# A decoder kernel on eight cores: the variance's constant moves to VectorE, the feed-forward and a causal tail are reordered, and products with zeros are put into six gaps

## The chip, the cores and the metric

The kernel runs on the 8 cores of one Trainium2 chip. Each core computes its own part of the output and no core waits for another. The metric is the device time of the slowest core in microseconds (us), as the median over several executions; lower is better. Within a core, TensorE (PE, with its weight loads shown as PEld) multiplies and transposes, VectorE (DVE), ScalarE (ACT) and GpSimd (POOL) compute on vectors, and SyncE (SP) issues transfers. TensorE's clock has two levels, 1.2 and 2.4 GHz; the trace gives the granted clock as a share of 2.4 GHz.

## The reference

Two decoder layers over x of 4 sequences x 256 tokens x 256 channels, with a layer normalisation after each of six blocks. Cut to what matters here:

```python
def _layernorm(x, axis=-1, eps=1e-05):
    m = jnp.mean(x, axis=axis, keepdims=True)
    v = jnp.var(x, axis=axis, keepdims=True)
    return (x - m) / jnp.sqrt(v + eps)

# layer 0, feed-forward: Hadamard turn, 8-bit activations, ternary weights
def act_quant(x):
    scale = 127.0 / jnp.clip(jnp.max(jnp.abs(x), axis=-1, keepdims=True), EPS)
    q = jnp.clip(jnp.round(x * scale), -128.0, 127.0) / scale
    ...
def h_bitlinear(x, w):
    xq = act_quant(fwht(x))
    wq = weight_quant(w)
    return jnp.einsum('bsh,oh->bso', xq, wq)
gate = h_bitlinear(hidden_states, w_gate)
up = h_bitlinear(hidden_states, w_up)
return h_bitlinear(jax.nn.silu(gate) * up, w_down)

x = _layernorm(x + _L0_attn_ref(...))    # 32 heads, decay bias
x = _layernorm(x + _L0_xattn_ref(...))   # top-76 mask of a graph
x = _layernorm(x + _L0_ffn_ref(...))
x = _layernorm(x + _L1_attn_ref(...))    # causal, 16 heads, latent keys and values
x = _layernorm(x + _L1_xattn_ref(...))   # 32 query heads on 8 key heads
x = _layernorm(x + _L1_ffn_ref(...))     # 8 experts, top 2
```

## The kernel before

Each core owns half of the tokens of one sequence: in layer 0 it computes all 256 tokens (two tiles of 128, numbered 0 and 1 by `a` or `i`), from the causal attention on its own 128. Every engine has one list of instructions, written out by hand in the order in which it runs them; semaphores tie the lists together. So the order on an engine is the order of the calls at the end of each `tensor`, `scalar`, `gpsimd` and `vector` function. `link` makes VectorE or GpSimd wait for its own instruction before the next one reads the result.

The stages in time on core 3: the first attention and the graph block up to 38 us, the feed-forward up to about 69 us, the causal attention up to 101, the cross-attention up to 125 and the experts up to 141.

A normalisation is in three parts. `norm_stats` (VectorE) forms mean and variance into `AG` (L160, L163). `norm_root` (GpSimd) adds the constant to the variance (L174) and raises it to the power -1/2 (L175). `norm_apply` (VectorE, L181) subtracts and multiplies. There are eight such roots on a core.

In the feed-forward, `quantise(a)` finds the largest magnitude of each turned token and from it two scales, `s[:, 3]` for the rounding on ScalarE (`rounded`) and `s[:, 4]` for the `Silu` on ScalarE (`gate`). `ternary_gate`, `ternary_up` and `ternary_down` round the weights, half by half (L1055; outputs TGT, TUT and TDT). `gate_up(a, half)` is the product with them on TensorE, `hidden(a, half)` multiplies gate by up on VectorE (L1017), `sums(a, level)` and the `butterflies` on GpSimd (L814) are the first levels of the 1024-wide Hadamard turn, `turn_hidden`, `rotate_hidden` and `turn_hidden_rounded` are its rest and the transposes on TensorE, `quantise_hidden(a)` is the second scale chain, and `down(a)` (L615) the last product.

Behind it, TensorE transposes the context's slots (L1136) and ScalarE copies them (L1313). `turn(i)` transposes the tokens (L1144), `latents(i)` is L1150 and `keys` L1165; `first_pass` (L1182) ends that stretch. At the end of the causal attention, `turn_values(pair)` transposes the weighed values (L1280), VectorE divides by the sums (L1397, L1398), `turn_back(pair)` transposes again (L1285), ScalarE copies (L1351) and `project(pair)` is the output product (L1289).

`warm_up(M, at, n)` issues n products of a 128x128 and a 128x512 tile that hold zeros (WARM), into a bank of PSUM that nobody reads; there are 58 of them in this kernel beyond the first twelve.

Of the kernel before, what the change touches and what calls it, by code (L numbers as in the profile page):

```python
# [294 lines left out]
def layer0(M):  # L295
# [525 lines left out]
    def gpsimd(pool):  # L821
# [58 lines left out]

        norm_root(M, pool, t, [0], stats, 1, rooted)
        norm_root(M, pool, t, [0], stats, 2, rooted, eps=GAM[:, 4:5])
        norm_root(M, pool, t, [1], stats, 3, rooted)

        norm_root(M, pool, t, [1], stats, 4, rooted, eps=GAM[:, 4:5])
# [29 lines left out]
        for a in range(TPS):  # L915
            norm_root(M, pool, t, [a], stats, 2 * TPS + a + 1, rooted)

    def vector(dve):
# [53 lines left out]
        def with_graph(i):  # L972
# [50 lines left out]
        def quantise_hidden(a):  # L1023
# [790 lines left out]
```

## Time and profile before

| | before |
|---|---|
| time, median of 3 runs | 144.94 us (144.93 to 145.34) |
| the profiled execution | 144.74 us |
| its span on the slowest core, core 3 | 143.0 us |
| spans of the other seven cores | 139.8 to 140.8 us |
| chain that ended last, by engine | PE 54%, DVE 22%, ACT 13%, issue 6%, POOL 3% |
| busy on core 3 | PE 119.4, DVE 89.9, ACT 71.0, POOL 46.8 us |

The profiled execution's own time is 1.74 us above its longest span: that is what lies around the span. The chain is followed back from the last instruction; "issue" in it is time in which an engine waited for nothing that the profile shows. Busy shares are averages over stages with different limits, and matmul ends are modelled.

### The profile page before, as it was taken

The page shows a single profiled execution, that of the slowest core. Times are in us where ns is not written, and L with a number is a line of the kernel's source. Part 1 is how long each engine was busy: PE and PEld are TensorE (multiplying, and loading weights), DVE is VectorE, ACT ScalarE, POOL GpSimd, SP SyncE. Part 2 cuts the span into 40 slices and gives each one's busy share as a digit, 9 for nine tenths or more (in the row PEclk, how much of TensorE's full clock was granted, in tenths as well). Part 3 has the DMA queues.
Part 4 walks back from the last instruction along what each step waited for, and adds up shares of the span by engine and source line. Part 5 has one row for each costly group of instructions (what it writes and reads, how often), then busy time and mean ns, then how long its engine had stood idle before and what let it go on. Part 6 is the DMA issues. An engine that isn't in the chain of part 4 may idle for free.

```text
span 143.0 us, 2604 instructions; the slowest of 8 cores (139.8 to 143.0 us)
## 1 busy us (share of the span) xinstructions
PE 119.4 (83%) x1005; PEld 71.9 (50%) x1005; DVE 89.9 (63%) x233; ACT 71.0 (50%) x120; POOL 46.8 (33%) x94
## 2 busy tenths in 40 slices
PE   6998998897969577985589999889769978999960
PEld 2464545484536226774466856744435533453640
DVE  0039999977979789999530177224898620756531
ACT  3034999867987593165524313610257776023410
POOL 6034899942540187850260000003830000110002
PEclk9999999999999999999955999999999999999999
DMA  3999989998000000000000000000000000000001
GB/s 91 249 307 316 322 304 320 284 325 321 39 0 5 0 2 0 0 0 0 0 5 0 0 0 5 0 0 7 0 0 0 5 0 0 0 5 0 0 0 37
DMA packets 2972, 10.54 MB, mean 74 GB/s; under 512 B 592, under 2 KB 1168, under 8 KB 2320
## 3 DMA queue, kind: packets, MB, share of 16 engines
q1 hardware_dynamic: 2816, 9.85, 21.7%
q10 hardware_dynamic: 144, 0.52, 1.4%
q8 instruction: 8, 0.13, 0.4%
q14 instruction: 4, 0.03, 0.1%
HBM read 10.24 MB, written 0.13 MB: 73 GB/s over the span
## 4 chain that ended last, share of the span: by engine, by line
PE 54%; DVE 22%; ACT 13%; issue 6%; POOL 3%; POOLq 0%; ACTq 0%; DVEq 0%
PE PS L1655 5%; PE PS L435 4%; PE PS L395 4%; PE PS L189 4%; PE PS L1485 3%; PE PS L1670 2%; PE PS L1475 2%; DVE STEPS L814 2%; PE PS L400 2%; DVE TDT L1055 2%; ACT STEPS L675 2%; PE PS L1165 2%; PE PS L407 2%; ACT STEPS L1548 2%; PE PS L1176 2%
## 5 line engine op out<-in xcount | busy, mean ns | idle before, releaser
L189 PE MATMUL PS<-WARM 128*128 128x512 bf16 x58 | 15.1, 384 | 0.0
L675 ACT ACTIVATE STEPS<-PS,FRONT 128x1024 f32<-128x1024 f32 x12 | 13.0, 1119 | 2.7 <-PE PS L435 2.7
L174 POOL TENSOR_SCALAR e_RS<-e_AG 128x1 f32<-128x1 f32 x2 | 0.6, 304 | 33.4 <-DVE e_AG L163 33.4
L1574 DVE TENSOR_REDUCE x_NM<-PS 128x4 f32<-128x1024 f32 x8 | 9.6, 1220 | 1.8 <-PE PS L1475 1.8
L814 POOL TENSOR_TENSOR STEPS<-STEPS 128x256 f32<-128x256 f32 x8 | 7.2, 912 | 8.2 <-DVE STEPS L1017 7.7
L1548 ACT ACTIVATE STEPS<-PS 128x512 f32<-128x512 f32 x16 | 8.6, 598 | 2.4 <-PE PS L1485 2.0
L849 POOL TENSOR_SCALAR_AFFINE_SELECT STEPS<-STEPS 128x1024 f32<-128x1024 f32 x8 | 8.6, 1093 | 2.1 <-ACT STEPS L675 2.1
L189 PEld LDWEIGHTS PS<-WARM 128*128 128x128 bf16 x58 | 5.7, 100 | 5.1 <-issue 0.2
L174 POOL TENSOR_SCALAR c_RS<-c_AG 128x1 f32<-128x1 f32 x1 | 0.2, 221 | 23.9 <-DVE c_AG L163 23.9
L435 PE MATMUL PS<-QM,QK 32*128 32x512 f32 x48 | 6.8, 639 | 1.1 <-ACT STEPS L675 0.7
L1655 PE MATMUL PS<-GU,STEPS 128*128 128x512 f32 x16 | 7.4, 598 | 0.0
L1485 PE MATMUL PS<-STEPS,KX 128*128 128x512 bf16 x16 | 5.2, 383 | 1.9 <-ACT STEPS L1555 0.7
L954 DVE MAX8 M<-TK 128x8 f32<-128x256 f32 x18 | 6.7, 416 | 0.0
L1372 DVE TENSOR_REDUCE NMP<-PS 128x4 f32<-128x1024 f32 x4 | 4.8, 1222 | 2.9 <-PE PS L1182 2.9
L958 DVE MATCH_REPLACE8 TK<-M,TK 128x256 f32<-128x256 f32 x16 | 6.5, 413 | 0.0
L395 PE MATMUL PS<-WARM 128*128 128x512 bf16 x12 | 5.3, 632 | 1.2 <-DVE WARM L920 1.2
L448 PE MATMUL PS<-STEPS,VM 128*32 128x128 f32 x192 | 6.3, 275 | 0.0
L448 PEld LDWEIGHTS PS<-STEPS,VM 128*32 128x32 f32 x192 | 4.9, 109 | 2.2 <-ACT VM L666 0.8
L922 DVE COPY QG<-PS 64x512 f32<-64x512 f32 x1 | 0.7, 683 | 8.4 <-PE PS L416 8.4
L1494 PE MATMUL PS<-STEPS,VX 128*32 128x128 f32 x128 | 5.6, 280 | 0.3
L1540 ACT COPY STEPS<-PS 128x512 bf16<-128x512 bf16 x4 | 2.2, 588 | 6.4 <-PE PS L1466 6.3
L814 DVE TENSOR_TENSOR STEPS<-STEPS 128x256 f32<-128x256 f32 x8 | 5.1, 678 | 0.0
(266 smaller groups left out, 288.6 us busy)
## 6 DMA issues: line engine op xcount, KB each, us to landing
GU<-in_GU SPq DMA_DIRECT2D x1, 2048.0 KB, 16.8
RAW<-in_gate SPq DMA_DIRECT2D x1, 1024.0 KB, 10.8
RAW<-in_up SPq DMA_DIRECT2D x1, 1024.0 KB, 13.8
RAW<-in_down SPq DMA_DIRECT2D x1, 1024.0 KB, 16.4
DN<-in_DN SPq DMA_DIRECT2D x1, 1024.0 KB, 18.2
CST<-in_const SPq DMA_DIRECT2D x1, 549.0 KB, 17.0
FRONT<-in_xq ACTq DMA_DIRECT2D x1, 512.0 KB, 5.1
FRONT<-in_Wvg SPq DMA_DIRECT2D x1, 512.0 KB, 7.7
```

Source lines behind the costliest of these rows:

```text
L189: M.nc.tensor.matmul(bank(M, at), M.WARM[:, 0:P], M.WARM[:, :], start=True, stop=True)
L395: nc.tensor.matmul(bank(M, 0), M.WARM[:, 0:P], M.WARM[:, :], start=True, stop=True)
L435: nc.tensor.matmul(bank(M, 2 * (s % 3) + g % 2), KT[rows, o, kt * P:(kt + 1) * P], QM[rows, :, o, qt * P:(qt + 1) * P], start=True, stop=T ...
L448: last = nc.tensor.matmul(bank(M, 6 + qt)[32 * i:32 * i + 32, chunk * P:(chunk + 1) * P], VM[:, kt, V_AT[m] + chunk, i, :], PR[:, s, g % 2 ...
L675: nc.scalar.activation(PR[:, s, :, :, :].rearrange("p g i q -> p (g i q)"), bank(M, 2 * (s % 3), 2), ACT.Exp, bias=bias, scale=0.125).then ...
L814: nc_eng.tensor_tensor(halves(dst, half * HF, HF, h)[which], lo, hi, op).then_inc(done, 1)
L849: nc.gpsimd.affine_select(out=v, in_=v, compare_op=ALU.is_ge, fill=0.0, base=0, pattern=[[0, 2 * I0], [1, P]], channel_multiplier=-1).then ...
L954: done[i] = t.inc(nc.vector.max(M8[:, i, :], TK[:, i, :] if k else SIM[:, i, :]))
L1485: nc.tensor.matmul(bank(M, second_bank(n, kt)), KX[:, half, j, kt * P:(kt + 1) * P], Q2[:, j, :, :].rearrange("p g q -> p (g q)"), start=T ...
L1548: nc.scalar.activation(PR[n % 3][:, kt, :, :].rearrange("p g q -> p (g q)"), bank(M, second_bank(n, kt)), ACT.Exp, scale=DX ** -0.5).then_ ...
L1574: nc.vector.tensor_reduce(NM[:, n // 2 * 2 * GX + n % 2:(n // 2 + 1) * 2 * GX:2], bank(M, 2 * (n % 2), 2).rearrange("p (g k) -> p g k", g=GX),
L1655: last = nc.tensor.matmul(bank(M, 2 + b), XT[:, c, :], M.GU[:, c, 4 * FI * b:4 * FI * (b + 1)], start=c == 0, stop=c == CH - 1)
```

## The change

Five things change. (1) `norm_stats` has an instruction more, which adds the constant to the variance on VectorE in place, and signals only then; `norm_root` loses its addition, so GpSimd's part is one instruction. (2) In `quantise` the rounding scale is the reciprocal itself and one instruction goes; each scale has its own signal, and `gate` waits for the second. In `quantise_hidden` two instructions become one. (3) On VectorE the second half of the up weights is rounded ahead of `quantise(1)`, and `sums(0, 1)` runs ahead of `hidden(1, 0)`. (4) At the causal attention's end `turn_values(1)` runs ahead of `project(0)`, and three products with zeros go. (5) Eighteen products with zeros are added: 2, 5 and 1 in the last part of the feed-forward, and 6, 3 and one more at the start of the causal attention.

```diff
-def norm_stats(M, dve, t, x, tiles, stats, to=None):
+def norm_stats(M, dve, t, x, tiles, stats, to=None, eps=EPS):
...
     for k, tile in enumerate(tiles):
-        last = nc.vector.bn_aggr(ag[:, tile, :], M.ST[:, tile, :])
+        link(dve, t, nc.vector.bn_aggr(ag[:, tile, :], M.ST[:, tile, :]))
+        last = nc.vector.tensor_scalar(ag[:, tile, 1:2], ag[:, tile, 1:2], eps, None, ALU.add)
     last.then_inc(stats, 1)
...
-    link(pool, t, nc.gpsimd.tensor_scalar(rs, ag[:, a:a + k, 1], eps, None, ALU.add))
-    nc.gpsimd.tensor_tensor(rs, rs, M.MHALF[:, 0:k], ALU.pow).then_inc(rooted, 1)
+    nc.gpsimd.tensor_tensor(rs, ag[:, a:a + k, 1], M.MHALF[:, 0:k], ALU.pow).then_inc(rooted, 1)
...
         rotate_hidden(1)
+        warm_up(M, 2, 2)
         turn_hidden_rounded(0)
+        warm_up(M, 2, 5)
         turn_hidden_rounded(1)
+        warm_up(M, 2, 1)
         down(0)
...
         def rounded(a):
-            act.wait_ge(am1, a + 1)
+            act.wait_ge(am1, 2 * a + 1)
...
         def gate(a, half):
+            act.wait_ge(am1, 2 * a + 2)
             act.wait_ge(gu, 4 * a + 2 * half + 1)
...
-            link(dve, t, nc.vector.tensor_scalar(s[:, 1:2], s[:, 0:1], 1.0 / 16, EPS, ALU.mult, ALU.max))
-            link(dve, t, nc.vector.reciprocal(s[:, 2:3], s[:, 1:2]))
-            nc.vector.tensor_scalar(s[:, 4:5], s[:, 1:2], M.SW[:, 0:1], 1.0 / 127, ALU.mult, ALU.mult)
-            nc.vector.tensor_scalar(s[:, 3:4], s[:, 2:3], 127.0 / 16, None, ALU.mult).then_inc(am1, 1)
+            link(dve, t, nc.vector.tensor_scalar(s[:, 1:2], s[:, 0:1], 1.0 / 127, EPS * 16 / 127, ALU.mult, ALU.max))
+            nc.vector.reciprocal(s[:, 3:4], s[:, 1:2]).then_inc(am1, 1)
+            nc.vector.tensor_scalar(s[:, 4:5], s[:, 1:2], M.SW[:, 0:1], 1.0 / 16, ALU.mult, ALU.mult).then_inc(am1, 1)
...
-            link(dve, t, nc.vector.tensor_scalar(s[:, 8:9], s[:, 7:8], s[:, 6:7], 1.0 / 32, ALU.mult, ALU.mult))
-            link(dve, t, nc.vector.tensor_scalar(s[:, 8:9], s[:, 8:9], EPS, None, ALU.max))
+            link(dve, t, nc.vector.tensor_scalar(s[:, 8:9], s[:, 7:8], s[:, 6:7], EPS / 127, ALU.mult, ALU.max))
...
         hidden(0, 0)
+        ternary_up(1)
         quantise(1)
-        ternary_up(1)
         hidden(0, 1)
         hidden_scale(1)
         sums(0, 0)
+        sums(0, 1)
         hidden(1, 0)
-        sums(0, 1)
         hidden(1, 1)
...
         last.then_inc(cT, 1)
+        warm_up(M, 5, 6)
         pe.wait_ge(M.late_loaded, 16 * 8)
...
         turn(0)
+        warm_up(M, 5, 3)
         latents(0)
-        warm_up(M, 5, 1)
+        warm_up(M, 5, 2)
...
         turn_back(0)
+        turn_values(1)
         project(0)
-        warm_up(M, 5, 1)
-        turn_values(1)
-        warm_up(M, 5, 2)
         turn_back(1)
         warm_up(M, 5, 1)
         project(1)
```

What stands on VectorE in the feed-forward before, from the first `hidden` (L1017) to the fourth; L1003 to L1007 are `quantise(1)`, TUT is the second half of the up weights:

```order
L1017 TENSOR_TENSOR STEPS<-STEPS,PS 128x512 [waits gu_4,tanhd_4]
L1003 TENSOR_REDUCE f_SC<-PS 128x1 [waits yh_4]
L1004 TENSOR_SCALAR f_SC<-f_SC 128x1 [waits dve_chain_2]
...
L1007 TENSOR_SCALAR f_SC<-f_SC 128x1
L1055 SCALAR_TENSOR_TENSOR TUT<-RAW,HALVES,QM 128x2x512 [waits signs_up_3]
L1017 TENSOR_TENSOR STEPS<-STEPS,PS 128x512 [waits gu_4,tanhd_4]
L1011 TENSOR_SCALAR f_SC<-f_SC,SW 128x1
L814 TENSOR_TENSOR STEPS<-STEPS 128x256 [waits hg_4,dve_chain_2]
L814 TENSOR_TENSOR STEPS<-STEPS 128x256 [waits hg_4]
L1017 TENSOR_TENSOR STEPS<-STEPS,PS 128x512 [waits gu_4,tanhd_4]
L814 TENSOR_TENSOR STEPS<-STEPS 128x2x128 [waits subbed_4,added_4] x2
```

The same place on VectorE in the changed kernel (L1020 is `hidden`, L1057 the weights, L1007 to L1010 `quantise(1)`, L818 the sums):

```order
L1020 TENSOR_TENSOR STEPS<-STEPS,PS 128x512 [waits gu_4,tanhd_4]
L1057 SCALAR_TENSOR_TENSOR TUT<-RAW,HALVES,QM 128x2x512 [waits signs_up_3]
L1007 TENSOR_REDUCE f_SC<-PS 128x1 [waits yh_4]
L1008 TENSOR_SCALAR f_SC<-f_SC 128x1 [waits dve_chain_2]
L1009 RECIPROCAL f_SC<-f_SC 128x1 [waits dve_chain_2]
L1010 TENSOR_SCALAR f_SC<-f_SC,SW 128x1
L1020 TENSOR_TENSOR STEPS<-STEPS,PS 128x512 [waits gu_4,tanhd_4]
L1014 TENSOR_SCALAR f_SC<-f_SC,SW 128x1
L818 TENSOR_TENSOR STEPS<-STEPS 128x256 [waits hg_4,dve_chain_2]
L818 TENSOR_TENSOR STEPS<-STEPS 128x256 [waits hg_4]
L818 TENSOR_TENSOR STEPS<-STEPS 128x2x128 [waits subbed_4,added_4] x2
L1020 TENSOR_TENSOR STEPS<-STEPS,PS 128x512 [waits gu_4,tanhd_4] x2
```

The up weights moved ahead of the second quantisation, and the second level of tile 0's sums moved ahead of tile 1's products.

What stands on TensorE around the start of the causal attention in the changed kernel, L189 being the products with zeros; before, no L189 stood ahead of L1147 or L1153, and one behind them:

```order
L615 MATMUL PS<-TDT,STEPS 128x256 [waits q2T_1_4]
L615 MATMUL PS<-TDT,STEPS 128x256 x3
L1138 MATMUL PS<-IDB,CS 128x128 [waits prepared_1,context_1]
L1138 MATMUL PS<-IDB,CS 128x128 x7
L189 MATMUL PS<-WARM 128x512 x6
L1147 MATMUL PS<-FRONT,X 128x128 [waits tokens_1,late_loaded_1]
L1147 MATMUL PS<-FRONT,X 128x128
L189 MATMUL PS<-WARM 128x512 x3
L1153 MATMUL PS<-RAW,WCT 128x128 [waits xT_sb_5]
L1153 MATMUL PS<-RAW,WCT 128x128
L189 MATMUL PS<-WARM 128x512 x2
L1168 MATMUL PS<-FRONT,WUT 128x128 [waits lat_sb_5]
```

The waits of the real instructions are the same as before; only what stands ahead of them has grown.

The causal attention's end on TensorE before (L1285 `turn_back`, L1289 `project`, L1280 `turn_values`):

```order
L1285 MATMUL PS<-FRONT 128x128 [waits oc_5]
L1289 MATMUL PS<-WO,RAW 128x256 [waits ot_sb_5]
L189 MATMUL PS<-WARM 128x512
L1280 MATMUL PS<-FRONT,RAW 128x128 [waits ov_sb_5]
L1280 MATMUL PS<-FRONT,RAW 128x128
L189 MATMUL PS<-WARM 128x512 x2
L1285 MATMUL PS<-FRONT 128x128 [waits oc_5]
L189 MATMUL PS<-WARM 128x512
L1289 MATMUL PS<-WO,RAW 128x256 [waits ot_sb_5]
```

and the same place now, where `turn_values` is L1284, `turn_back` L1289 and `project` L1293:

```order
L1289 MATMUL PS<-FRONT 128x128 [waits oc_5]
L1284 MATMUL PS<-FRONT,RAW 128x128 [waits ov_sb_5]
L1284 MATMUL PS<-FRONT,RAW 128x128
L1293 MATMUL PS<-WO,RAW 128x256 [waits ot_sb_5]
L1289 MATMUL PS<-FRONT 128x128 [waits oc_5]
L189 MATMUL PS<-WARM 128x512
L1293 MATMUL PS<-WO,RAW 128x256 [waits ot_sb_5]
```

The second pair's transposes no longer stand behind the first pair's projection.

## Rows read from the trace of the kernel before

**Rows 1.** Spans and mean granted TensorE clock, three of the cores

```profile
core 0: 140.3 us, clock 0.988
...
core 2: 140.2 us, clock 0.997
core 3: 143.0 us, clock 0.976
```

**Rows 2.** Core 3 by stretch: length, busy by engine, granted clock, DMA

```profile
65.00:66.00 1.00, 0.23 (x2) 0.23 (x3) 0.96 (x3) 1.00 (x2) 0.00 (x0) 1.00 0.00 0
...
71.00:72.00 1.00, 0.41 (x2) 0.20 (x2) 0.91 (x3) 0.98 (x2) 0.00 (x0) 0.92 0.08 16
...
78.00:79.00 1.00, 1.00 (x7) 0.85 (x6) 0.00 (x0) 0.27 (x1) 0.00 (x0) 0.67 0.00 0
```

**Rows 3.** Core 3's PE in order of time, down product to first pass

```profile
67.25 1.92 PE L615 MATMUL PS<-TDT,STEPS 128*128 128x256 bf16 x16 [0.38 <-DVE TDT L1055]
...
71.06 0.41 PE L1144 MATMUL PS<-FRONT,X 128*128 128x128 f32 x2 [1.44 <-DVE X L181]
...
81.42 1.15 PE L1182 MATMUL PS<-RAW 32*128 32x256 f32 x16
```

**Rows 4.** Core 2, the same two instructions

```profile
66.86 1.92 PE L615 MATMUL PS<-TDT,STEPS 128*128 128x256 bf16 x16 [0.39 <-DVE TDT L1055]
...
78.67 1.15 PE L1182 MATMUL PS<-RAW 32*128 32x256 f32 x16
```

**Rows 5.** Core 0, the same two instructions

```profile
65.76 1.92 PE L615 MATMUL PS<-TDT,STEPS 128*128 128x256 bf16 x16 [0.39 <-DVE TDT L1055]
...
78.70 1.15 PE L1182 MATMUL PS<-RAW 32*128 32x256 f32 x16
```

**Rows 6.** Instructions on RS, core 3: ns least/median/most, first and last start

```profile
L175 POOL TENSOR_TENSOR RS<-RS,MHALF x6: 567/572/1457, 32.5 to 72.4; 128x1 f32<-128x1 f32 x6
L174 POOL TENSOR_SCALAR RS<-AG x4: 221/224/284, 32.2 to 72.1; 128x1 f32<-128x1 f32 x4
```

**Rows 7.** Core 3 in order of time, the third root

```profile
38.41 0.28 POOL L174 TENSOR_SCALAR RS<-AG 128x1 f32<-128x1 f32 x1 [0.34 <-DVE AG L163]
38.53 1.28 DVE L1055 SCALAR_TENSOR_TENSOR TGT<-RAW,HALVES,QM 128x1024 bf16<-128x1024 f32 x1
38.78 1.46 POOL L175 TENSOR_TENSOR RS<-RS,MHALF 128x1 f32<-128x1 f32 x1
```

**Rows 8.** Core 3 in order of time, feed-forward, VectorE and ScalarE

```profile
47.19 1.28 DVE L1055 SCALAR_TENSOR_TENSOR TUT<-RAW,HALVES,QM 128x1024 bf16<-128x1024 f32 x1
47.31 0.57 ACT L737 ACTIVATE FRONT<-PS,CST,f_SC 128x256 f32<-128x256 f32 x1 [0.83 <-DVE f_SC L1007]
47.77 0.68 ACT L741 ACTIVATE STEPS<-PS,f_SC 128x512 f32<-128x512 f32 x1
...
49.23 0.69 DVE L1017 TENSOR_TENSOR STEPS<-STEPS,PS 128x512 f32<-128x512 f32 x1 [0.77 <-PE PS L558]
...
51.96 0.69 DVE L1017 TENSOR_TENSOR STEPS<-STEPS,PS 128x512 f32<-128x512 f32 x1 [0.62 <-ACT STEPS L741]
```

**Rows 9.** Instructions on f_SC, core 3: one small VectorE operation

```profile
L1031 DVE TENSOR_SCALAR f_SC<-f_SC x2: 153/154/154, 61.8 to 64.3; 128x1 f32<-128x1 f32 x2
```

**Rows 10.** Core 3 in order of time, the causal attention's end

```profile
91.94 0.44 PE L1280 MATMUL PS<-FRONT,RAW 128*128 128x128 f32 x2 [0.55 <-DVE RAW L1390]
...
92.42 0.21 DVE L1397 RECIPROCAL c_RD<-PS 128x8 f32<-128x8 f32 x1 [0.53 <-PE PS L1280]
...
93.58 0.42 DVE L1390 COPY RAW<-PS 128x256 f32<-128x256 f32 x1 [0.63 <-PE PS L1252]
...
95.32 0.21 DVE L1397 RECIPROCAL c_RD<-PS 128x8 f32<-128x8 f32 x1 [1.31 <-PE PS L1280]
```

**Rows 11.** Core 3 in order of time, the step into the experts

```profile
124.74 0.35 DVE L1719 TENSOR_SCALAR STEPS<-STEPS,e_AG 128x256 f32<-128x256 f32 x1
...
125.15 0.44 PE L1644 MATMUL PS<-FRONT,STEPS 128*128 128x128 f32 x2
```

More of the change, by code:

```diff
@@ L162, in norm_stats, with norm_root @@
     for k, tile in enumerate(tiles):
-        last = nc.vector.bn_aggr(ag[:, tile, :], M.ST[:, tile, :])
+        link(dve, t, nc.vector.bn_aggr(ag[:, tile, :], M.ST[:, tile, :]))
+        last = nc.vector.tensor_scalar(ag[:, tile, 1:2], ag[:, tile, 1:2], eps, None, ALU.add)
     last.then_inc(stats, 1)
-def norm_root(M, pool, t, tiles, stats, n, rooted, eps=EPS, to=None):
+def norm_root(M, pool, tiles, stats, n, rooted, to=None):
     nc = M.nc
@@ L879, in gpsimd @@
         nc.gpsimd.tensor_copy(M.MQK[:, :], M.CST[:, C_MQK:C_MQK + S]).then_inc(M.prepared, 1)
[L881 to L885, printed above, removed]
+        norm_root(M, pool, [0], stats, 1, rooted)
+        norm_root(M, pool, [0], stats, 2, rooted)
+        norm_root(M, pool, [1], stats, 3, rooted)
+        norm_root(M, pool, [1], stats, 4, rooted)
         for a in range(TPS):
@@ L915, in gpsimd @@
         for a in range(TPS):
-            norm_root(M, pool, t, [a], stats, 2 * TPS + a + 1, rooted)
+            norm_root(M, pool, [a], stats, 2 * TPS + a + 1, rooted)
     def vector(dve):
@@ L975, in with_graph @@
             link(dve, t, nc.vector.scalar_tensor_tensor(Y[:, i, :], Y[:, i, :], M.RS[:, i:i + 1], GA[:, i, :], ALU.mult, ALU.add))
-            norm_stats(M, dve, t, Y[:, i:i + 1, :], [i], stats)
+            norm_stats(M, dve, t, Y[:, i:i + 1, :], [i], stats, eps=GAM[:, 4:5])
         dve.wait_ge(ld_raw[0], 16)
@@ L1003, in quantise @@
             link(dve, t, nc.vector.tensor_reduce(s[:, 0:1], y, AX.X, ALU.max, apply_absolute_value=True))
-            link(dve, t, nc.vector.tensor_scalar(s[:, 1:2], s[:, 0:1], 1.0 / 16, EPS, ALU.mult, ALU.max))
-            link(dve, t, nc.vector.reciprocal(s[:, 2:3], s[:, 1:2]))
-            nc.vector.tensor_scalar(s[:, 4:5], s[:, 1:2], M.SW[:, 0:1], 1.0 / 127, ALU.mult, ALU.mult)
-            nc.vector.tensor_scalar(s[:, 3:4], s[:, 2:3], 127.0 / 16, None, ALU.mult).then_inc(am1, 1)
+            link(dve, t, nc.vector.tensor_scalar(s[:, 1:2], s[:, 0:1], 1.0 / 127, EPS * 16 / 127, ALU.mult, ALU.max))
+            nc.vector.reciprocal(s[:, 3:4], s[:, 1:2]).then_inc(am1, 1)
+            nc.vector.tensor_scalar(s[:, 4:5], s[:, 1:2], M.SW[:, 0:1], 1.0 / 16, ALU.mult, ALU.mult).then_inc(am1, 1)
         def hidden_scale(a):
             s = SC[a]
-            link(dve, t, nc.vector.tensor_scalar(s[:, 6:7], s[:, 1:2], M.SW[:, 1:2], 1.0 / 127, ALU.mult, ALU.mult))
+            link(dve, t, nc.vector.tensor_scalar(s[:, 6:7], s[:, 1:2], M.SW[:, 1:2], 1.0 / (16 * 32 * 127), ALU.mult, ALU.mult))
         def hidden(a, half):
@@ L1036, in quantise_hidden @@
                 nc.vector.tensor_scalar(R2[a][:, HF:FF], hbank(a, 1), s[:, 10:11], M.MAG, ALU.mult, ALU.add).then_inc(r2_1, 1)
-            link(dve, t, nc.vector.tensor_scalar(s[:, 11:12], s[:, 8:9], M.SW[:, 2:3], 1.0 / 127, ALU.mult, ALU.mult))
+            link(dve, t, nc.vector.tensor_scalar(s[:, 11:12], s[:, 8:9], M.SW[:, 2:3], None, ALU.mult))
         def quantised_hidden(a):
@@ L1358, in gpsimd @@
             nc.gpsimd.tensor_tensor(XB[rows, :], M.X[rows, i, :], M.WOB[rows, :], ALU.add).then_inc(xb, 1)
-        norm_root(M, pool, t, [0], stats, 1, rooted, to=(AG, RS))
+        norm_root(M, pool, [0], stats, 1, rooted, to=(AG, RS))
     def vector(dve):
@@ L1711, in gpsimd @@
         t = M.pool_chain
-        norm_root(M, pool, t, [0], stats, 1, rooted, to=(AG[0], RS[0]))
-        norm_root(M, pool, t, [0], stats, 2, rooted, to=(AG[1], RS[1]))
+        norm_root(M, pool, [0], stats, 1, rooted, to=(AG[0], RS[0]))
+        norm_root(M, pool, [0], stats, 2, rooted, to=(AG[1], RS[1]))
     def vector(dve):
```

2 lines of the change are left out of this document (1 added, 1 removed).

## The prediction, made before the changed kernel was run

> **What bounds the kernel now.** I read the spans of all cores first, because the metric is the slowest core. Core 3 ends at 143.0 us and core 2 at 140.2, and their mean granted clocks are 0.976 and 0.997 [rows 1]. So part of the slowest core's time is TensorE at 1.2 GHz. The granted clock by stretches shows where: on core 3 it is 1.00 up to 71 us, 0.92 in the microsecond from 71 and 0.67 in that from 78 [rows 2]. A share s of a microsecond at half clock shows as 1 - s/2, so the fall is at about 71.84 and the return at about 78.66: 6.8 us at 1.2 GHz. What did TensorE do before it fell? In the list in order of time, it has finished the feed-forward's down product and a short group of transposes, and then idles 1.44 us until the normalised tokens come [rows 3]. What does it cost? From the down product to the first pass, core 3 takes 81.42 - 67.25 = 14.17 us [rows 3], core 2, whose clock did not fall there, 78.67 - 66.86 = 11.81 [rows 4]: 2.36 us. Core 0 takes 78.70 - 65.76 = 12.94 [rows 5], so a shorter fall (its mean clock is 0.988 [rows 1]) costs 1.13. Without it core 3 would end at 140.6.
>
> The chain of waits then tells which engine sets the pace elsewhere: VectorE nearly without a gap from 36 to 66 us, then mostly TensorE, with handovers at every normalisation.
>
> **The clock.** The eighteen products with zeros fill the pauses between 62 and 73 us. A free slot must be there, or they delay real work. After the last real product before each pause they take 0.22 us each at 2.4 GHz (512 columns; an estimate from the sixteen 128x256 down products, which take 1.92 us [rows 4], 0.12 for half the columns). The six behind the slots' transposes take 1.3 us of a pause of 1.44 [rows 3]; the three take 0.65 while ScalarE copies, the five 1.1 while the second tile is scaled and rounded, and the two and the one are short. All fit, narrowly, so I cost them at nothing; if VectorE comes sooner than now by more than the slack, they cost up to 0.2. What is worth having is that TensorE no longer pauses before 71.84. I take the whole 2.36 as gained on core 3, the bounds being nothing (the clock falls anyway) and 2.36. **-2.36**.
>
> **The constant on VectorE.** Each root loses the GpSimd addition, 0.22 us [rows 6], and its link, 38.78 - 38.69 = 0.09 [rows 7], and gains one small VectorE operation, 0.15 [rows 9] and about 0.05 for the link (an estimate between 0 and that 0.09): 0.31 against 0.20. Where the root stands on the path, at the end of the causal attention and at the very end, each gives 0.11: **-0.22**. The first root is ready long before it is used, and in the root after the feed-forward ScalarE's two copies of the slots hold the next step, so both give nothing. In the step into the experts the centred tokens do not need the root, but now wait for the addition: VectorE's subtraction ends at 125.09 and TensorE starts its transposes at 125.15 [rows 11], so all 0.20 arrives there: **+0.20**.
>
> The second and third root lie where VectorE is the bound. Their additions move it by 0.20 each, **+0.40**. GpSimd's shorter part would have to win that back at the third root, and it can't: its power took 1.46 us there instead of the usual 0.57 [rows 6, 7], because it started at 38.78 while VectorE rounded weights from 38.53 to 39.81, and it ended 0.43 after them. Now it would start at 38.8 and the rounding at 38.95, so it still ends behind it. The bounds are 0 and 0.5. On the row, the power ended 0.43 after VectorE's instruction, as if stopped for its length. The Trainium skill (SBUF — State Buffer, Who interferes with whom) says that VectorE with two SBUF inputs and GpSimd exclude each other on a shared port, and that the first to issue keeps it. By that the power, now first by 0.14, would run in 0.57 and the rounding would wait: the next use comes at 40.7 instead of 40.8, and the term would be +0.3.
>
> At the fourth root the extra operation is paid for by the one that `quantise(0)` loses.
>
> **The scale chains.** Each `quantise_hidden` loses one operation with its link, 0.15 + 0.05 [rows 9]. Both tiles' chains stand on VectorE's path one behind the other, up to the last weights' rounding for which the down product waits 0.38 us [rows 3]: **-0.40**, bounds 0 and 0.40.
>
> **The feed-forward's order.** Before, `hidden(0, 1)` started at 49.23, released by the up product, which had waited for the weights that ended at 48.47 [rows 8]. With weights first and `quantise(1)` second, VectorE's work up to 48.47 is the same less the operation that went (0.14 to 0.20); the rounding scale needs one further operation less (0.2), so it is there at 48.1 to 48.2. But ScalarE's list has `rounded(1)` ahead of `gate(0, 1)`, so now the gate is queued behind a wait on `quantise(1)`: 48.17 + 0.57 + 0.68 [rows 8] = 49.42. That is 0.19 later. The up product itself is early and hidden. Behind it, moving `sums(0, 1)` ahead fills the 0.62 us that VectorE waited for ScalarE before 51.96 [rows 8]. Net 0.19 - 0.62 = **-0.43**, bounds +0.2 (the sums wait for GpSimd's halves instead) and -0.6.
>
> **The causal tail.** For the first pair, transposes at 91.94 led to the reciprocal at 92.42, 0.48 later. The second pair's values were copied at 93.58 + 0.42 = 94.00, yet its reciprocal started at 95.32 [rows 10], because the first projection and a product with zeros stood ahead. Now it starts at about 94.04 + 0.48 = 94.52. The projection (0.4 us of issue) then fills the time in which VectorE divides. **-0.80**, bounds -0.4 and -0.8.
>
> **The sum.** -2.36 - 0.22 + 0.20 + 0.40 - 0.40 - 0.43 - 0.80 = -3.61. The profiled execution took 144.74 us (its span 143.0 and 1.74 around it), 0.20 under the median of the three runs. 144.74 - 3.61 = 141.13; I say **141.1 us**. No other core passes core 3: they gain the same 1.25 of structure, and the longest of them is 140.8 now.
>
> **Rivals.** *The clock falls anyway* on some core, in the same place. For it: products with zeros may not weigh as much as real ones, eight cores enter the stretch at different times, and one is enough. Against it: this kernel keeps its clock at 1.00 in other stretches with such products, and even from 65 to 66 us with TensorE busy 0.23 us [rows 2]. Then only the structure is won, 144.74 - 1.25 = 143.5, and products that take twice as long with no slack add up to 0.5: 143.5 to 144.0. With a short fall of core 0's kind, 141.1 + 1.13 = 142.3.
>
> *The products or the new order meet a new wait.* If the five products stand in front of the second tile and the sums wait for GpSimd, the feed-forward gives back its 0.83 and 0.2 more: 142.1.
>
> *Slower than before:* the clock falls at the causal tail, where three products with zeros have gone, and stays down through the cross-attention. Place: from 95 us on, TensorE being the chain there. Price: 2.36 per 6.8 us at 1.2 GHz, 0.35 for each. It decides when 0.35 x t exceeds 3.6 + 0.4, so from 11.5 us at the low level; then 144.74 - 3.61 + 4.5 = 145.6 for 13 us. Against it: 14 products with zeros follow the last projection directly, and the pauses now are hardly longer. The page's clock line has no low digit after 79 us on core 3, and transposes alone held it at 65 us [rows 2]. The Trainium skill (TensorE: Matmul & The Clock Gate, Part 4) says that transposes don't count as activity for the gate. By that, what is left in this tail hardly counts, the fall would come and the time would be 145.6; this trace disagrees, with 1.00 in a stretch of transposes and pauses [rows 2].
>
> **Numbers.** The forecast (clock up on every core, structure about as summed, 140.5 to 141.8) 65%. A fall as long as now 10%, a short one 8%, a new wait 8%, more gain than summed (the rounding chain gives more, down to 140.2) 5%, slower 4%. The range 140.3 to 143.0 leaves out the long fall and slower cases. A measurement of this kernel tells about 0.3% from no change, 0.43 us. Faster by more than that: all but the last case and the worst of the long fall, 94%; same 2%, slower 4%.
>
> **What would show it.** The granted clock should be 1.00 from 62 to 80 us on all cores, and the down product to the first pass 11.8 us; the slowest core should be within 0.5 us of the others' median. The third root's power should still take over 1 us or VectorE's rounding beside it start late. VectorE should show no wait for ScalarE between `sums(0, 0)` and the third `hidden`, and wait for it before the second. The second reciprocal of the tail should start 0.5 us after its transposes. The transposes into the experts should come 0.2 us later behind the cross-attention. A clock at half anywhere in the chain would make the prediction wrong, by more than all other terms.

## The result, and the profile after

The changed kernel takes **141.49 us** (median of 4 executions, 141.15 to 141.89), against 144.94 for the kernel before (144.87 to 145.34): a ratio of 0.976, 95% interval 0.972 to 0.979. The forecast was 141.1, range 140.3 to 143.0. The profiled execution took 141.15 us, its longest span is 139.4. One execution of the kernel without the feed-forward's eight products, in which one die ran far slower as a whole (149.59 us), is left out below.

The first thing to look at is again the spans of the cores ([rows 1] before):

```profile
core 0: 139.4 us, clock 1.000
...
core 2: 139.4 us, clock 0.996
core 3: 139.2 us, clock 0.996
```

The eight cores now lie between 138.5 and 139.4; none stands out. Core 3 by stretch shows no low clock where [rows 2] had 0.92 and 0.67 (columns as there):

```profile
65.00:66.00 1.00, 1.00 (x10) 0.88 (x9) 0.96 (x2) 0.74 (x2) 0.00 (x0) 1.00 0.00 0
...
71.00:72.00 1.00, 0.83 (x6) 0.64 (x6) 0.30 (x3) 0.27 (x1) 0.71 (x2) 1.00 0.06 16
...
78.00:79.00 1.00, 1.00 (x15) 0.86 (x18) 0.00 (x0) 0.63 (x2) 0.00 (x0) 1.00 0.00 0
```

TensorE on core 3 in order of time, from the down product to the first pass ([rows 3] before). L189 are the products with zeros:

```profile
66.44 1.92 PE L615 MATMUL PS<-TDT,STEPS 128*128 128x256 bf16 x16 [0.17 <-DVE TDT L1057]
68.19 0.61 PE L1138 MATMUL PS<-IDB,CS 128*128 128x128 bf16 x8
68.64 1.46 PE L189 MATMUL PS<-WARM 128*128 128x512 bf16 x6
70.10 0.41 PE L1147 MATMUL PS<-FRONT,X 128*128 128x128 f32 x2
70.34 0.81 PE L189 MATMUL PS<-WARM 128*128 128x512 bf16 x3
71.33 0.71 PE L1153 MATMUL PS<-RAW,WCT 128*128 128x128 f32 x4 [0.17 <-ACT RAW L1330]
71.88 0.59 PE L189 MATMUL PS<-WARM 128*128 128x512 bf16 x2
...
78.25 0.93 PE L1185 MATMUL PS<-RAW 32*128 32x256 f32 x12
```

The pause of 1.44 us is gone, and 78.25 - 66.44 = 11.81 us, on every core, where core 3 took 14.17.

**A way to compare two executions closely.** A core's span carries the arrival of its weights: the first graph addition on VectorE (L979, before L975) starts anywhere from 34.2 to 35.7 us on the eight cores of the kernel before. From there on the cores of one kernel agree within 0.07 us as long as the clock stays up. So I take, on each core, the times between fixed instructions, and give the median of eight. The marks are the two graph additions, the first reduction of `quantise_hidden` (L1027, now L1030), the down product, the first pass, the two tail reciprocals, the experts' transposes and the output's last step (L1756).

```
us between marks              before   after   change  forecast
graph addition 1 -> 2          4.65     4.50   -0.15    +0.40
-> first reduction            19.68    19.98   +0.30    -0.43
-> down product                7.22     6.84   -0.38    -0.40
-> first pass, core 3         14.17    11.81   -2.36    -2.36
-> reciprocal 1               10.99    11.00    0.00     0.00
-> reciprocal 2                2.90     2.12   -0.78    -0.80
-> experts' transposes        29.82    29.85   +0.03    +0.09
-> output                     15.31    15.18   -0.13    -0.11
whole way, core 3            104.76   101.29   -3.47    -3.61
whole way, clock up          102.39   101.28   -1.11    -1.25
```

The end is as forecast, and two lines in it are not.

**Third root.** GpSimd and VectorE on core 3 ([rows 7] before; L175 is the power, L164 the addition, L1057 the rounding of weights, L979 the second graph addition):

```profile
38.02 0.15 DVE L164 TENSOR_SCALAR AG<-AG 128x1 f32<-128x1 f32 x1
38.25 0.65 POOL L175 TENSOR_TENSOR RS<-AG,MHALF 128x1 f32<-128x1 f32 x1 [1.10 <-DVE AG L164]
38.41 1.28 DVE L1057 SCALAR_TENSOR_TENSOR TGT<-RAW,HALVES,QM 128x1024 bf16<-128x1024 f32 x1
39.60 0.48 DVE L979 SCALAR_TENSOR_TENSOR Y<-Y,RS,GA 128x256 f32<-128x256 f32 x1
```

The power is through before VectorE's rounding is, and the graph addition waits for nothing. In the kernel before it did wait:

```profile
40.35 0.48 DVE L975 SCALAR_TENSOR_TENSOR Y<-Y,RS,GA 128x256 f32<-128x256 f32 x1 [0.54 <-POOL RS L175]
```

**Feed-forward.** Core 3 in order of time, VectorE, ScalarE and GpSimd picked from one stretch ([rows 8] before; L1020 `hidden`, L1007 and L1009 `quantise(1)`, L818 the sums, L740 `rounded`, L745 `gate`):

```profile
40.73 1.28 ACT L774 ACT_TABLE_LOAD   x1
42.03 0.56 ACT L740 ACTIVATE FRONT<-PS,CST,f_SC 128x256 f32<-128x256 f32 x1
...
44.99 0.69 DVE L1020 TENSOR_TENSOR STEPS<-STEPS,PS 128x512 f32<-128x512 f32 x1 [0.20 <-ACT STEPS L745]
45.60 1.28 DVE L1057 SCALAR_TENSOR_TENSOR TUT<-RAW,HALVES,QM 128x1024 bf16<-128x1024 f32 x1
...
48.10 0.68 ACT L745 ACTIVATE STEPS<-PS,f_SC 128x512 f32<-128x512 f32 x1
48.81 0.69 DVE L1020 TENSOR_TENSOR STEPS<-STEPS,PS 128x512 f32<-128x512 f32 x1 [1.10 <-ACT STEPS L745]
...
49.66 3.00 DVE L818 TENSOR_TENSOR STEPS<-STEPS 128x256 f32<-128x256 f32 x4
52.58 1.27 DVE L1020 TENSOR_TENSOR STEPS<-STEPS,PS 128x512 f32<-128x512 f32 x2
53.77 1.43 DVE L818 TENSOR_TENSOR STEPS<-STEPS 128x256 f32<-128x256 f32 x2
```

Three things are to be seen: the table load ends at 42.01 and what follows starts at 42.03, so it was the load that `rounded(0)` waited for, and `hidden(0, 0)` now waits 0.20; `hidden(0, 1)` waits 1.10 for the gate; and the wait of 0.62 before the third `hidden` is gone, but the four sums take 3.00 us.

**Tail.** The second pair on core 3 ([rows 10] before; L1284 the transposes, L1399 the reciprocal):

```profile
89.25 0.21 DVE L1399 RECIPROCAL c_RD<-PS 128x8 f32<-128x8 f32 x1 [0.53 <-PE PS L1284]
...
90.89 0.44 PE L1284 MATMUL PS<-FRONT,RAW 128*128 128x128 f32 x2 [0.27 <-DVE RAW L1392]
91.17 0.60 PE L1293 MATMUL PS<-WO,RAW 128*128 128x256 f32 x2
91.36 0.21 DVE L1399 RECIPROCAL c_RD<-PS 128x8 f32<-128x8 f32 x1 [0.53 <-PE PS L1284]
```

The two reciprocals are 2.11 us apart on this core, where they were 2.90 apart in the kernel before.

### The profile page after: what moved, and what is told of

Its sections match the earlier page's. It is cut to its first block, busy times and chain, and to the rows that moved or that the text cites. A ratio compares the mean times of both kernels' runs of the same rounds, so it can differ in the third digit from the quotient of the medians.

```text
span 139.4 us, 2625 instructions; the slowest of 8 cores (138.5 to 139.4 us)
## 1 busy us (share of the span) xinstructions
PE 117.8 (84%) x1011; PEld 70.4 (50%) x1020; DVE 91.4 (66%) x238; ACT 70.7 (51%) x120; POOL 44.7 (32%) x85
## 4 chain that ended last, share of the span: by engine, by line
PE 34%; DVE 23%; issue 18%; ACT 15%; DMA 5%; POOL 1%; POOLq 0%; SPq 0%; another core or an unknown queue 0%; ACTq 0%; DVEq 0%
DMA FRONT<-in_Wk 5%; PE PS L435 4%; ACT STEPS L1550 3%; DVE x_NM L1576 3%; DVE STEPS L818 2%; PE PS L1487 2%; DVE TDT L1057 2%; ACT STEPS L678 2%; PE PS L407 2%; DVE f_SC L1030 2%; PE PS L1185 2%; PE PS L1477 2%; PE PS L1496 2%; PE PS L1242 2%; PE PS L189 1%
## 5 line engine op out<-in xcount | busy, mean ns | idle before, releaser
L189 PE MATMUL PS<-WARM 128*128 128x512 bf16 x68 | 17.6, 379 | 0.2
L175 POOL TENSOR_TENSOR e_RS<-e_AG,MHALF 128x1 f32<-128x1 f32 x2 | 1.3, 636 | 34.1 <-DVE e_AG L164 34.1
L818 POOL TENSOR_TENSOR STEPS<-STEPS 128x256 f32<-128x256 f32 x8 | 8.2, 1051 | 7.6 <-DVE STEPS L1020 7.2
L189 PEld LDWEIGHTS PS<-WARM 128*128 128x128 bf16 x73 | 7.0, 99 | 6.0 <-issue 0.2
L175 POOL TENSOR_TENSOR RS<-AG,MHALF 128x1 f32<-128x1 f32 x6 | 3.4, 570 | 18.0 <-DVE AG L164 18.0
L175 POOL TENSOR_TENSOR c_RS<-c_AG,MHALF 128x1 f32<-128x1 f32 x1 | 0.5, 548 | 21.3 <-DVE c_AG L164 21.3
L1487 PE MATMUL PS<-STEPS,KX 128*128 128x512 bf16 x13 | 4.3, 383 | 2.8 <-ACT STEPS L1550 1.1
L818 DVE TENSOR_TENSOR STEPS<-STEPS 128x256 f32<-128x256 f32 x8 | 5.7, 761 | 0.0
L395 PE MATMUL PS<-WARM 128*128 128x512 bf16 x12 | 4.7, 571 | 1.2 <-DVE WARM L924 1.2
```

Source lines behind the costliest of these rows:

```text
L189: M.nc.tensor.matmul(bank(M, at), M.WARM[:, 0:P], M.WARM[:, :], start=True, stop=True)
L818: nc_eng.tensor_tensor(halves(dst, half * HF, HF, h)[which], lo, hi, op).then_inc(done, 1)
L1487: nc.tensor.matmul(bank(M, second_bank(n, kt)), KX[:, half, j, kt * P:(kt + 1) * P], Q2[:, j, :, :].rearrange("p g q -> p (g q)"), start=T ...
```

## The experiments

Twelve kernels ran. Medians of whole executions scatter by half a microsecond with the arrival of weights and the clock, so each is read by its marks first. "Fall" means a core with a mean clock of at most 0.989 whose span is over 0.8 us above the median over its kernel's cores and executions. The kernel before ran again beside these: its medians were 145.22 us (13 executions), 144.85 (25), 144.87 (11) and 144.83 (11). Among the 25, 6 took 142.2 to 143.4 us and had no core with a mean clock under 0.98; the other 19 took 144.7 to 145.5. A ratio below leaves out part of the executions of the kernel before, and it mixes those with and without the long fall, so it says less than the medians.

```
kernel                    n  median (range)          whole way  executions with a fall
changed kernel            4  141.49 (141.15-141.89)  101.28      0
no products              10  143.75 (142.19-143.90)  to 103.78  10
before + 18 products      4  142.18 (142.02-142.31)  102.40      0
without feed-forward's 8  4  141.38 (141.22-141.38)  101.29      0
before + 6 products       6  142.66 (142.41-143.52)  102.38      2
old tail                  4  142.08 (142.05-142.19)  102.07      0
old order, both moves    10  141.37 (140.43-142.66)  100.97      5
old order of sums        12  141.75 (140.93-142.80)  101.21      7
constant on GpSimd        6  141.25 (140.79-141.47)  101.35      0
centred first            10  141.24 (140.79-142.11)  101.10      1
early table load          5  141.14 (141.00-141.79)  101.02      1
three combined            5  140.54 (140.35-141.14)  100.52      1
three + 8 products        6  140.53 (140.31-141.60)  100.52      2
```

**The products with zeros: taken out, and alone.**

```diff
-        warm_up(M, 2, 2)
         turn_hidden_rounded(0)
-        warm_up(M, 2, 5)
         turn_hidden_rounded(1)
-        warm_up(M, 2, 1)
...
-        warm_up(M, 5, 6)
...
-        warm_up(M, 5, 3)
         latents(0)
-        warm_up(M, 5, 2)
+        warm_up(M, 5, 1)
```

This is the first of the two kernels; the second puts the same lines, with the signs turned, into the kernel before.

> The changed kernel without its eighteen added products with zeros (the one product that stood before keys is back), everything else as changed. My theory, that these products alone keep the granted clock at 1.00 from 62 to 80 us and are worth 2.36 us on the slowest core: the clock falls again near 71.5 us on at least one core, the down product to the first pass takes about 14.2 us there, and the time is 141.5 + 2.4 = 143.9. Rival, that the new order and the shorter chains moved the cores together and this keeps the clock up by itself: the clock stays at 1.00, 141.5 us. A short fall, as core 0 had before, would give 142.6.

> The kernel before with nothing but the eighteen products with zeros. My theory: the granted clock holds at 1.00 on all cores, the down product to the first pass takes 11.8 us everywhere, and the time is 144.9 - 2.4 = 142.5. Rival, that products with zeros in the pauses are not enough without the shorter pauses of the new order: the clock falls as before and the time is 144.9, or up to 145.4 with the products at half speed in the way.

Without them all ten executions had a fall, nine of them a long one (mean clock near 0.969), and the median is 143.75, 2.26 over the changed kernel. The profiled one took 14.17 and 14.28 us from down product to first pass on two cores, 12.94 and 12.95 on two, 11.81 or 11.82 on four. Core 0 of that kernel:

```profile
66.78 1.92 PE L615 MATMUL PS<-TDT,STEPS 128*128 128x256 bf16 x16 [0.38 <-DVE TDT L1054]
...
80.95 1.15 PE L1181 MATMUL PS<-RAW 32*128 32x256 f32 x16
```

With them alone all eight cores took 11.82, every other stretch is that of the kernel before to 0.01 us, and the median fell to 142.18 (ratio 0.987, 0.974 to 1.000). Core 3 of the kernel with the products alone:

```profile
66.63 1.92 PE L615 MATMUL PS<-TDT,STEPS 128*128 128x256 bf16 x16 [0.17 <-DVE TDT L1058]
...
78.45 1.15 PE L1186 MATMUL PS<-RAW 32*128 32x256 f32 x16
```

All traces together say the same. In the two kernels without these products the clock fell behind 71 us on 9 of 16 cores; in the twelve with at least the six in the long pause it fell there on none of 96. So the products hold the clock by themselves, and cost nothing.

**Which of them?**

```diff
-        warm_up(M, 2, 2)
...
-        warm_up(M, 2, 5)
...
-        warm_up(M, 2, 1)
```

This is taken from the changed kernel. The second kernel is the one before, with one line:

```diff
         last.then_inc(cT, 1)
+        warm_up(M, 5, 6)
```

> The changed kernel without the eight products inside the feed-forward's end (2, 5 and 1 behind the turned hidden tiles); the six behind the slots' transposes, the three and the two around the latents stay. Theory A, that the long pause just ahead of the fall (1.44 us before 71.06 in the kernel before) is what let the clock go: the clock stays at 1.00 and the time is 141.5. Theory B, that the stretch from 62 to 66 us counts as well: the clock falls on some core near 71 us, with 142.6 for a short fall and 143.9 for a long one.

> The kernel before with only six of the eighteen products with zeros, those behind the slots' transposes, which fill the pause of 1.44 us ahead of the fall. Theory: that pause, the longest between 62 and 73 us, decides, and six products are enough: no core falls there, the down product to the first pass takes 11.8 us on all, and the median is 142.2 as with all eighteen. Rival: the pauses behind it (for the latents and their copy) or ahead of it weigh as much, and a long fall still comes on some core in most executions: 144.8; or only the short one: 143.5.

The changed kernel kept its clock without the eight in the feed-forward: four executions, no fall. In the kernel before, the six in the long pause alone take the fall behind 71 us away, on all 8 cores of the profile (11.81 or 11.82). But on one core another fall shows, earlier. Core 6 by stretch, columns as in [rows 2]:

```profile
54.00:55.00 1.00, 0.27 (x2) 0.21 (x2) 1.00 (x2) 0.74 (x2) 1.00 (x2) 1.00 0.00 0
55.00:56.00 1.00, 1.00 (x4) 0.80 (x4) 1.00 (x1) 0.00 (x0) 1.00 (x2) 0.62 0.00 0
56.00:57.00 1.00, 1.00 (x4) 0.82 (x3) 1.00 (x2) 0.00 (x0) 0.97 (x1) 0.50 0.00 0
57.00:58.00 1.00, 1.00 (x4) 0.73 (x4) 0.96 (x3) 0.00 (x0) 0.33 (x1) 0.50 0.00 0
58.00:59.00 1.00, 1.00 (x5) 0.86 (x4) 1.00 (x2) 0.00 (x0) 1.00 (x5) 0.67 0.00 0
```

and what TensorE did ahead of it (L189 products with zeros, L575 `turn_hidden(0)`, L591 `rotate_hidden(0)`):

```profile
50.63 1.03 PE L189 MATMUL PS<-WARM 128*128 128x512 bf16 x4
52.98 1.09 PE L575 MATMUL PS<-FRONT,STEPS 128*128 128x128 f32 x8 [1.32 <-DVE STEPS L814]
54.79 0.82 PE L591 MATMUL PS<-CST,STEPS 128*128 128x256 f32 x2 [0.73 <-ACT STEPS L751]
```

Two pauses, 1.32 and 0.73 us, with a short group of transposes between. That core's way to the down product is 8.42 us instead of 7.22. The first theory holds for the place it spoke of; that one pause is the only weak place does not. The median, 142.66, is 0.46 above the 142.2 that it gave. In five of the six executions some core shows a mean clock of 0.984 to 0.987; only the profiled one shows where, so the place of the others is open.

**The tail as before.**

```diff
         turn_back(0)
-        turn_values(1)
         project(0)
+        warm_up(M, 5, 1)
+        turn_values(1)
+        warm_up(M, 5, 2)
         turn_back(1)
```

> The changed kernel with the causal attention's tail in the old order (first projection, a product with zeros, then the second pair's values, two products with zeros). My theory: the second pair's reciprocal comes 3.38 us after the first pair's transposes again instead of 2.58, and all of it reaches the end: 141.5 + 0.8 = 142.3. Rival, that a later wait takes part of it back (the projection's own end or the normalisation behind it): 141.7 to 141.9.

2.90 us between the reciprocals again instead of 2.12, everything else unchanged to 0.01: 102.07 - 101.28 = 0.79 on the way. The median rose by 0.59; the rest of 0.2 is within the scatter of the starts.

**The feed-forward's order.**

```diff
         hidden(0, 0)
-        ternary_up(1)         # the first move
         quantise(1)
+        ternary_up(1)
...
         sums(0, 0)
-        sums(0, 1)            # the second move
         hidden(1, 0)
+        sums(0, 1)
```

> The changed kernel with both moves of the feed-forward's list on VectorE undone: quantise(1) ahead of ternary_up(1), hidden(1, 0) ahead of sums(0, 1). As I forecast it, the moves gave 0.43 us, so undoing them costs 0.43: 141.9. The trace of the changed kernel speaks against it: from the second normalised tile to the last reduction of the hidden tiles VectorE lost 0.31 us against the kernel before, so if the moves are the cause, undoing them gives up to 0.3 back: 141.2. If the loss has another cause (ScalarE's table load in front of rounded(0)), the time is 141.5 either way.

> The changed kernel with only sums(0, 1) and hidden(1, 0) back in the old order; ternary_up(1) stays ahead of quantise(1). Theory A: sums(0, 1) ahead of hidden(1, 0) makes VectorE wait for GpSimd's halves, the four sums taking 3.0 us instead of 2.6 and the pair standing 0.4 longer: undoing it gives 0.1 to 0.3 back, 141.2 to 141.4. Theory B, my forecast: the move fills a wait of 0.62 us for ScalarE, and undoing it costs 0.6 less what the sums lose: 141.8 to 142.1. With the run beside it that undoes both moves, the difference is the price of ternary_up(1) ahead of quantise(1), forecast at 0.19 lost.

The way from the second graph addition to the first reduction was 19.98 us in the changed kernel. With both moves undone it is 19.68, as in the kernel before; with the second alone undone, 19.91. So moving the weights ahead costs 0.23 (forecast 0.19), and moving the sums ahead costs 0.07 (forecast a gain of 0.62). That 19.68 stands for both kernels is chance: the combined kernel below, in the old order and with the table load out of the way, takes 19.40, 0.28 less. I put that down to the shorter chains of `quantise`, which no run takes out alone; the load, at 0.26, takes nearly all of it back. VectorE on core 3 with the sums back in place, where the wait to be filled is 0.39 and no longer 0.62, since the weights stand ahead:

```profile
50.29 1.26 DVE L818 TENSOR_TENSOR STEPS<-STEPS 128x256 f32<-128x256 f32 x2
51.95 0.69 DVE L1020 TENSOR_TENSOR STEPS<-STEPS,PS 128x512 f32<-128x512 f32 x1 [0.39 <-ACT STEPS L745]
52.55 1.42 DVE L818 TENSOR_TENSOR STEPS<-STEPS 128x256 f32<-128x256 f32 x2
53.89 0.67 DVE L1020 TENSOR_TENSOR STEPS<-STEPS,PS 128x512 f32<-128x512 f32 x1
```

From the first sum to `sums(1, 0)` this takes 4.20 us (50.29 to 54.49), in the changed kernel 4.11 (49.66 to 53.77); the pair behind takes 0.16 longer in the changed kernel (1.36 instead of 1.20). The wait goes, and slower sums take its place: of the eight on VectorE a single one takes from 0.41 to 0.95 us, by whether GpSimd's half runs beside it, and the median of the eight rose from 0.67 to 0.94:

```profile
L818 DVE TENSOR_TENSOR STEPS<-STEPS x8: 412/935/948, 49.7 to 57.7; 128x256 f32<-128x256 f32 x8
```

But the second move may be worth something. With the sums in the old place 5 of 10 and 7 of 12 executions had a fall. Core 4 of the latter's profile shows where, ahead of a clock of 0.50 from 56 us (its way to the down product is 8.23 instead of 6.84):

```profile
53.42 1.09 PE L575 MATMUL PS<-FRONT,STEPS 128*128 128x128 f32 x8 [1.45 <-DVE STEPS L818]
55.24 1.04 PE L591 MATMUL PS<-CST,STEPS 128*128 128x256 f32 x2 [0.73 <-ACT STEPS L755]
```

It is the place seen above. In the changed kernel the sums are done earlier for TensorE, and it pauses less there:

```profile
52.71 1.09 PE L575 MATMUL PS<-FRONT,STEPS 128*128 128x128 f32 x8 [0.78 <-DVE STEPS L818]
```

Counted over the changed kernel and those of its variants that keep the late products: 2 of 33 executions fell with the sums ahead, 15 of 33 with them behind. That the shorter pause is the reason is argued from two traces and not shown, and the last kernel below speaks against it. In whole executions the order's loss of 0.30 is nearly given back (medians 141.37 and 141.49); which of the two is better in the median these runs can't tell.

**The constant back on GpSimd.**

```diff
-        link(dve, t, nc.vector.bn_aggr(ag[:, tile, :], M.ST[:, tile, :]))
-        last = nc.vector.tensor_scalar(ag[:, tile, 1:2], ag[:, tile, 1:2], eps, None, ALU.add)
+        last = nc.vector.bn_aggr(ag[:, tile, :], M.ST[:, tile, :])
...
+    link(pool, t, nc.gpsimd.tensor_scalar(rs, ag[:, a:a + k, 1], eps, None, ALU.add))
```

> The changed kernel with the constant added by GpSimd ahead of each power, as in the kernel before, and nothing else undone. By the terms of my forecast (0.22 gained at two roots, 0.20 lost at the experts, 0.40 lost at the second and third root) this gains 0.38: 141.1. By the trace of the changed kernel (0.14 gained at the causal tail and 0.14 at the very end, 0.18 lost at the experts, 0.15 gained between the second root and the third, and 0.3 lost to ScalarE's table load, which may remain) it costs 0.25: 141.7; without the loss at the table load, 142.0.

Between the graph additions 4.66 instead of 4.50: the power takes 1.46 us again and VectorE waits 0.54. Then 19.80 instead of 19.98: a VectorE operation less, and the table load no longer in front of `rounded(0)`. Then 29.82 instead of 29.85, and 15.31 instead of 15.18. In sum 101.35 against 101.28: the constant's move is worth 0.07 us, neither the loss of 0.38 that the forecast's terms give nor the gain of 0.25. The median, 141.25, says nothing beyond scatter.

No execution of this kernel had a fall by the table's measure, yet in each of the six some core shows a mean clock of 0.984. The trace shows it on cores 3 and 7: on core 3 the granted clock is 0.70, 0.50, 0.50 and 0.59 in the four microseconds from 48 us, behind pauses of 0.91 and 0.71 us of TensorE. Their way from the second graph addition to the first reduction is 19.80 and 19.79, that of the other six 19.80 or 19.81. So here a fall cost nothing: VectorE sets the pace in that stretch.

**Centred first, table early.**

```diff
-        norm_stats(M, dve, t, Y, [0], stats, to=AG[0])
-        dve.wait_ge(stats, 1)
+        link(dve, t, nc.vector.bn_stats(M.ST[:, 0, :], Y[:, 0, :]))
+        link(dve, t, nc.vector.bn_aggr(AG[0][:, 0, :], M.ST[:, 0, :]))
         nc.vector.tensor_scalar(YC[:, 0, :], Y[:, 0, :], AG[0][:, 0, 0:1], None, ALU.subtract).then_inc(x_done, 1)
+        nc.vector.tensor_scalar(AG[0][:, 0, 1:2], AG[0][:, 0, 1:2], EPS, None, ALU.add).then_inc(stats, 1)
```

That is the kernel that centres first, in the step into the experts on VectorE. The other one moves a line on ScalarE:

```diff
+        act.preload_act_table(ACT.Silu)
         act.wait_ge(scale_sb, 1)
...
         not_under(1, columns(1), signs_up)
-        act.preload_act_table(ACT.Silu)
         rounded(0)
```

> The changed kernel, with one move: in the step into the experts VectorE subtracts the mean from the tokens before it adds the constant to the variance, so that TensorE's transposes don't wait for the addition. If the transposes are on the path there, as the 0.18 us that they came later in the changed kernel says, this gives 0.2: 141.3. Rival: the root then comes 0.35 later (the subtraction stands ahead of it on VectorE) and becomes what the experts wait for, and nothing is gained or up to 0.15 lost: 141.5 to 141.6.

> The changed kernel with ScalarE's load of the Silu table moved from behind the last rounding signs of the up weights to ahead of the first, into a wait of 0.94 us for VectorE. Theory: the load (1.28 us, 40.73 to 42.01 on core 3) is what the first hidden product waits 0.20 us for, since the chain ahead of it no longer waits for GpSimd; moving it gives 0.20 between the second normalised tile and the last reductions, 141.3. Rival: the wait of 0.20 is for the up product or the token copy instead and stays, or the signs, 0.34 later, hold the first gate weights: 141.5 or 0.1 more.

Both do what was said, and the table load a little more (0.20 expected). The way into the experts fell from 29.85 to 29.66 (0.19), and nothing behind it changed though the root came later. With the table early, second graph addition to first reduction is 19.72 instead of 19.98 (0.26): `hidden(0, 0)` no longer waits, and `rounded(0)` waits for VectorE again:

```profile
34.45 1.28 ACT L768 ACT_TABLE_LOAD   x1
...
41.91 0.56 ACT L740 ACTIVATE FRONT<-PS,CST,f_SC 128x256 f32<-128x256 f32 x1 [1.05 <-DVE f_SC L1009]
```

**Combined,** with the old order, and with products in the weak place:

```diff
-        warm_up(M, 6, 4)      # second kernel only
+        warm_up(M, 6, 9)
         turn_hidden(0)
+        warm_up(M, 6, 3)
```

> The changed kernel with the feed-forward's old order on VectorE, the tokens centred ahead of the constant in the experts, and the early table load. If the three gains are independent, 0.30 + 0.19 + 0.20, the way from the first graph addition to the output's last step takes 101.28 - 0.69 = 100.6 us. The clock should still fall by 1.4 us on some core in part of the executions, as with the old order alone, since TensorE again idles 1.3 us for sums and 0.7 us for ScalarE's copy: median 140.8 to 141.2. Rival: that fall was chance, and the median is 140.8 with no core below a mean clock of 0.99.

> As the run beside it, with five more products with zeros ahead of the first hidden tile's transposes and three behind them. If TensorE's pauses of 1.3 and 0.7 us there are what the clock fell behind, no core falls there any more and the median is 141.49 - 0.69 = 140.8. If the fall has another cause, the spread is that of the run beside it. If the products are in the way, the stage between the sums and the last reductions grows by up to 0.2.

The whole way is 100.52 us in both, 0.76 less than in the changed kernel (0.69 expected; with the table early the order is worth 0.32). The medians are 140.54 and 140.53, ratios 0.973 (0.966 to 0.979) and 0.974 (0.968 to 0.980) to the kernel before; 140.8 to 141.2 and 140.8 were expected. This beats both kernels. The products in the weak place cost nothing and left TensorE a pause of 0.24 us ahead of `turn_hidden(0)` instead of 1.32, but they didn't end the falls: 2 of 6 executions against 1 of 5. So the expectation that these two pauses are what the clock falls behind is not borne out. No trace caught one of these falls, so where they are is open.

## Why the forecast held, and where it did not

**The clock: right,** place, cause and size. Without the products a long fall in nine of ten executions, with them alone none in four; 14.17 to 11.81 on core 3. Eighteen were more than needed: in one trace six held it there. That all fit at no cost was right too: no stretch is longer for them.

**The slower rival** did not come: no core's clock fell in the causal tail. The Trainium skill (TensorE: Matmul & The Clock Gate, Part 4) says that a transpose doesn't count as busy in the way a product does. The tail, which has many beside its products, kept 1.00 all the same; the falls at 55 us, with nothing but transposes between two pauses ahead of them, would suit that rule. No run here separates the transposes from the pauses.

**Scale chains** of `quantise_hidden` (-0.40, measured -0.38), **causal tail** (-0.80, -0.78), **two roots** (-0.22, -0.27), **experts** (+0.20, +0.18): right, and the old tail and the centring each gave theirs back alone.

**Second and third root: wrong step.** "It can't": I held that GpSimd's power would still end behind VectorE's rounding, since it would start 0.14 ahead. The stretch was to grow by 0.40 and shrank by 0.15. The two additions did cost their 0.4; the power, starting 0.16 us ahead of the rounding rather than 0.25 behind, took 0.65 instead of 1.46, and the wait of 0.54 that the next row of the trace showed went away. I had read the length of the power, and not what VectorE waited for it. Issue order is what the Trainium skill (SBUF — State Buffer, Who interferes with whom) says decides, and I put it at +0.3, since the rounding would then wait. Its first half agrees; of the second the trace shows nothing, the rounding took 1.28 as ever.

**The feed-forward's order: wrong step,** the second of its two. The gate behind `quantise(1)` was sized well (0.19, measured 0.23). "Fills the 0.62 us" was not: the place fills, but with sums that slow each other down, 0.07 lost. I had named that bound (+0.2) and chosen the other end. I had also taken the wait from the kernel before; with the weights ahead it was 0.39. And I had left out that the move shortens TensorE's pause in front of `turn_hidden(0)`, behind which the clock fell in two traces.

**The table load: missed.** A part of the third root's gain was lost at once, because ScalarE's load, 0.41 us early before, now came last. Moving it gave 0.26.

The two wrong steps, 0.55 too dear and 0.73 too cheap, nearly cancel; with the smaller ones the sum missed by 0.14 on core 3, and the median by 0.36. That is luck, not accuracy.

## What to carry to other kernels

Where cores of one kernel differ, compare the same two instructions on all of them first, and look at TensorE's pauses ahead of the place where a clock falls, and at whether TensorE sets the pace there: a fall cost 2.36 us in one stretch and nothing in another. Products with zeros in such a pause cost nothing here and were worth more than all the rest together (2.36 against 1.11 us on core 3). Filling an engine's wait with work that it shares with another engine may only turn the wait into slower instructions. When a wait goes away, ask what was next to last: here a table load, put there when there was time for it.

## What was unexpected of the hardware

- A 128x256 addition on VectorE took 0.41 us when it started with GpSimd idle and 0.93 when GpSimd's, started 0.08 us ahead, ran beside it; GpSimd's took 1.70 instead of 0.73 when VectorE's rounding of weights, of 1.28, was 0.16 ahead (45.76 after 45.60). A small power on GpSimd that was 0.16 ahead of such a rounding took 0.65 and did not delay it.
- The clock's fall differs from execution to execution and from core to core, by nothing that these runs show: before, it took three lengths on eight cores (0, 1.13 and 2.36 us) that ran the same instructions, and 6 of 25 executions had none of the longest.
